# A post-norm transformer layer on eight cores: how sums of squares, second-stage attention and first-stage scores are put in order

### What is the reference?

```python
def layer(x, w_qkv, w_out, w_up, w_down):         # x [8, 4096, 1024], 16 heads of 64
    q, k, v = split_heads(x @ w_qkv)
    s = where(causal, q @ k.T / sqrt(64), -big)
    x = layernorm(x + softmax(s) @ v @ w_out)
    wt = lambda w: sign(w) * (abs(w) > 0.5 * mean(abs(w)))   # ternary weights
    rms = lambda a: a / (sqrt(mean(a * a)) + 1e-8)
    h = gelu(rms(x) @ wt(w_up).T)                 # 4096 wide
    return layernorm(x + rms(h) @ wt(w_down).T)
```

### What was edited?

Three orders change. The sums of squares of q and k of a pair and chunk go together into one use of a work bank, by eight matmuls with two columns, and the bound takes four matmuls that spread them along a row; before, they took three uses. In the first stage the scores of two units are issued back to back, then the filler of both, then the v products of both (the second stage did so before). The second-stage units of chunks 1 to 7 form one list, dealt to the steps in proportion to their filler, where each chunk had two steps of its own. For that, all heads' results go through DRAM, and `acc` and `hsq` share memory with `xn`.

```diff
@@ -37,7 +37,7 @@
 SECOND = [5, 6, 7, 4]
 NQS = 6
 NPB = 5
-BATCH = 1
+BATCH = 2
...
-            work.defer(6, lambda: norm(p, c, "k"))
             yield 2 * MM512
...
-            work.defer(6, lambda: norm(p, c, "q"))
+            work.defer(7, lambda: norm(p, c))
...
-        def norm(p, c, w):
-            n = W_ORDER.index(p)
-            i = 2 * (c % 2) + n if n < 2 else (n * NCH + c) % 4
-            self.prior["norm", p, c] = (i, norm_slot.get(i))
-            take("norm", w, p, c)
-            put("norm", w, p, c)
-            give("norm", w, p, c)
-            norm_of[w] = ("norm", w, p, c)
-            if w == "q":
-                work.defer(4, lambda: bound(p, c, i))
-
-        def bound(p, c, i):
+        def norm(p, c):
+            take("norm", p, c)
+            put("norm", p, c)
+            give("norm", p, c)
+            normed_last[0] = (p, c)
+            work.defer(4, lambda: bound(p, c))
+
+        def bound(p, c):
             take("bound", p, c)
             put("bound", p, c)
             give("bound", p, c)
-            norm_slot[i] = (p, c)
             seen.add(("bias", p, c))
...
                 put("att_out", p, c)
+                outs[c] += 1
+                load_att()
+
+        outs, next_att = [0] * NCH, [0, 0]
+
+        def load_att():
+
+
+            c = next_att[0]
+            if c < NCH and outs[c] == NP and next_att[1] == c:
+                put("load_att", c)
+                next_att[0] += 1
...
-                put("load_att", 0)
...
-                if tt == 3 and c + 1 < NCH:
-                    put("load_att", c + 1)
+                if tt == 3:
+                    next_att[1] += 1
+                    load_att()
...
+        todo = deque(u for c in range(1, NCH)
+                     for u in self.att_units(SECOND, c))
+        filler = [0.0, 0.0] + [
+            32 * MM512 + 16 * MM128 + (s % 2 == 0) * 32 * MM128
+            + (s > 2) * (60 + 128 * MM512) for s in range(2, 16)]
+        share = len(todo) / sum(filler)
+        owed = 0.0
...
             work.add(*gens)
             if s < 16:
-                c = s // 2
-                units = self.att_units(SECOND, c)
-                m = len(units) // 2
-                units = units[:m] if s % 2 == 0 else units[m:]
-                pace = total / len(units)
+                owed += share * filler[s]
+                count = 2 * round(owed / 2) if s < 15 else len(todo)
+                owed -= count
+                units = [todo.popleft() for _ in range(count)]
+                pace = filler[s] / len(units)
                 if s == 2:
                     pace *= 2.0
                 for n in range(0, len(units), 2):
-                    for unit in units[n:n + 2]:
-                        emit_sc(*unit)
-                        if unit[2] == (4 * c + 2,):
-                            load_q(4 * c + SECOND.index(unit[0]) + NQS)
+                    for p, c, js in units[n:n + 2]:
+                        emit_sc(p, c, js)
+                        if js == (4 * c + 2,):
+                            load_q(4 * c + SECOND.index(p) + NQS)
                     work.pull(pace * len(units[n:n + 2]))
                     drain(LAG, 1)
                 work.add(*late)
...
-    att_h = nc.dram_tensor("att_s", [S, 128 * G1], BF16)
+    att_h = nc.dram_tensor("att_s", [S, D], BF16)
...
+    turns = ExitStack()
+    acc = sb(turns, "acc", [128, 512], F32)
+    hsq = sb(turns, "hsq", [128, 512], F32)
+    turns.close()
     xn = sb(two, "xn", [128, 2, D], BF16)
-    acc = sb(two, "acc", [128, 512], F32)
-    hsq = sb(two, "hsq", [128, 512], F32)
...
-                    w.wait_ge(sq_done, n_sq[which, p, c])
+                    p, c = row[1:]
+                    k, n = fill["norm", p, c]
+                    w.wait_ge(const_in, 80)
+                    w.wait_ge(sq_done, n_sq["q", p, c])
                     w.wait_ge(emptied[k], n - 1)
-                    e.matmul(mm[k][:], blk[:], sqb[:, 0 if which == "k" else 1],
-                             start=True, stop=True).then_inc(filled[k], 1)
+
+
+                    for v in range(8):
+                        ins = e.matmul(
+                            mm[k][:, 2 * v:2 * v + 2],
+                            sqb[:, v // 4,
+                                128 * (v % 4):128 * (v % 4) + 128],
+                            bass.AP(blk, 0, [[128, 128], [64, 2]]),
+                            start=True, stop=True)
+                    ins.then_inc(filled[k], 1)
                 elif kind == "bound":
                     p, c = row[1:]
                     k, n = fill["bound", p, c]
-                    w.wait_ge(nrb_done, n_bias[p, c])
+                    col = p * NCH + c
+                    w.wait_ge(kx_done, n_kx[p, c])
                     w.wait_ge(emptied[k], n - 1)
-                    i = prior["norm", p, c][0]
-                    e.matmul(mm[k][:, 0:1], o64[:], nrb[:, i, 0:1], start=True,
-                             stop=True).then_inc(filled[k], 1)
+                    for v in range(4):
+                        ins = e.matmul(
+                            mm[k][:, 128 * v:128 * v + 128],
+                            bass.AP((kx, qx)[v // 2], 2 * col + v % 2,
+                                    [[128, 128], [0, 128]]),
+                            idn[:], start=True, stop=True)
+                    ins.then_inc(filled[k], 1)
...
-                    e.reduce_max(nrm[:, i, j:j + 1], mm[k][:], axis=AX.X
+
+
+                    links += 1
+                    e.reduce_max(knew[:, c % 2], kq[:, 0], axis=AX.X
+                                 ).then_inc(dve_link, 1)
+                    e.reduce_max(qx[:, col], kq[:, 1], axis=AX.X
                                  ).then_inc(emptied[k], 1)
-                    w.wait_ge(emptied[k], n)
-                    if which == "k":
...
-                                     ).then_inc(nrb_done, 1)
+                        e.tensor_max(kx[:, col], kx[:, col - 1],
+                                     knew[:, c % 2]).then_inc(kx_done, 1)
...
+                    e.reduce_max(m[:, 0:4],
+                                 mm[k][:].rearrange("p (v n) -> p v n", n=128),
+                                 axis=AX.X).then_inc(emptied[k], 1)
+                    w.wait_ge(emptied[k], n)
+                    e.tensor_mul(m[:, 4:6], m[:, 0:2], m[:, 2:4]
+                                 ).then_inc(prod_done, 1)
...
-                    if p < G1:
-                        a = n_ast[p, c]
-                        if a >= 2:
-                            w.wait_ge(*turn(ast_out, a - 2))
-                        dst = bass.AP(ast, 512 * (a % 2),
-                                      [[1024, 128], [64, 2], [128, 4],
-                                       [1, 64]])
-                    else:
-                        if c > 0:
...
-                        dst = bass.AP(atto, 128 * p, [[4 * D, 128], [64, 2],
-                                                      [D, 4], [1, 64]])
+                    a = n_att[p, c] - 1
+                    if a >= 2:
+                        w.wait_ge(*turn(ast_out, a - 2))
+                    dst = bass.AP(ast, 512 * (a % 2),
+                                  [[1024, 128], [64, 2], [128, 4], [1, 64]])
...
+
+                        k, n = fill["sums", i // 2 - 1]
+                        w.wait_ge(filled[k], n)
...
+                    m = mx[:, (n_bias[p, c] - 1) % 4]
+                    w.wait_ge(const_in, 80)
+                    w.wait_ge(prod_done, n_bias[p, c])
+                    e.tensor_tensor(m[:, 6:7], m[:, 4:5], m[:, 5:6], ALU.add
+                                    ).then_inc(pool_link, 1)
+                    w.wait_ge(pool_link, links + 1)
+                    e.tensor_tensor(m[:, 8:9], m[:, 6:7], power(0, 1), ALU.pow
+                                    ).then_inc(pool_link, 1)
+                    w.wait_ge(pool_link, links + 2)
+                    links += 2
+                    e.tensor_scalar(bias[:, col:col + 1], m[:, 8:9],
                                     -0.125 * 1.01, 30.0, ALU.mult, ALU.add
                                     ).then_inc(bias_done, 1)
...
-                    for p in range(G1):
-                        w.wait_ge(*turn(ast_out, n_ast[p, c]))
+                    for p in range(NP):
+                        w.wait_ge(*turn(ast_out, n_att[p, c] - 1))
...
-                        atto[:, :, 0:128 * G1],
+                        atto[:],
```

More of the change, by code:

```diff
@@ L164, in build @@
         seen = set()
-        norm_slot = {}
-        norm_of = {}
+        normed_last = [None]
         slot_end, pair_end = {}, {}
@@ L193, in qkv @@
             yield from gemm("k", p, c)
-            self.prior["sq", "k", p, c] = norm_of.get("k")
+            self.prior["sq", "k", p, c] = normed_last[0]
             put("k_out", p, c)
@@ L198, in qkv @@
             give("k", p, c)
-            work.defer(6, lambda: norm(p, c, "k"))
             yield 2 * MM512
             yield from gemm("q", p, c)
```

(123 more changed lines are left out.)

### What does the profiler show before the change?

One profiled execution on the slowest core, in us unless ns is written; L12 is line 12 of the kernel. 1 busy time (PEld: TensorE's weight loads), 2 busy tenths in 40 slices (PEclk: granted clock), 3 DMA queues, 4 the chain that ended last, 5 costly groups with the idle time before them and its releaser, 6 DMA issues.

```text
span 2255.2 us, 56353 instructions; the slowest of 8 cores (2245.7 to 2255.2 us)
## 1 busy us (share of the span) xinstructions
PE 2117.0 (94%) x21250; PEld 1304.3 (58%) x21250; DVE 1258.4 (56%) x2229; ACT 1330.6 (59%) x1372; POOL 352.6 (16%) x574
## 2 busy tenths in 40 slices
PE   5999989999989888999999999999999999999998
PEld 2555555555555556566656656656565565656665
DVE  2466666788777446555645644545344343434654
ACT  1577777778777774344454465565756667676111
POOL 3222122322222220110110110110101010000110
PEclk9999999999999998999999999999999999999999
DMA  9246464545444523232212313212021221212221
GB/s 155 63 138 172 141 171 143 145 118 144 128 129 122 159 96 126 73 95 97 90 60 97 101 49 97 87 63 97 25 95 43 85 76 58 72 52 77 84 67 55
DMA packets 97320, 222.24 MB, mean 99 GB/s; under 512 B 26016, under 2 KB 48928, under 8 KB 96544
## 3 DMA queue, kind: packets, MB, share of 16 engines
q1 hardware_dynamic: 90240, 201.85, 28.3%
q0 software_dynamic: 6816, 16.78, 4.6%
HBM read 199.71 MB, written 35.67 MB: 104 GB/s over the span
## 4 chain that ended last, share of the span: by engine, by line
PE 78%; ACT 7%; issue 6%; DVE 6%; DMA 2%; DVEq 0%; POOL 0%; ACTq 0%; POOLq 0%; SPq 0%
PE mm L870 19%; PE mm L894 18%; PE sc L787 11%; PE pv L811 10%; PE mm L726 8%; ACT pb L1226 6%; PE mm L843 5%; PE mm L739 4%; PE mm L751 2%; DVE kt L926 1%; DVE vs L960 1%; PE mm L829 1%; PE mm L856 1%; DMA xT<-xt 1%; ACT L1226 1%
## 5 line engine op out<-in xcount | busy, mean ns | idle before, releaser
L1226 ACT ACTIVATE pb<-sc,bias 128x1024 bf16<-128x1024 f32 (+1 forms) x1088 | 1141.8, 1088 | 471.0 <-PE sc L787 457.4
L894 PE MATMUL mm<-wdn,hT 128*128 128x512 fp8e4 x2048 | 485.0, 380 | 0.0
L870 PE MATMUL mm<-xnT,wup 128*128 128x256 bf16 x4096 | 456.1, 273 | 5.0 <-issue 2.1
L870 PEld LDWEIGHTS mm<-xnT,wup 128*128 128x128 fp8e4 x4096 | 398.4, 98 | 55.8 <-issue 9.0
L811 PEld LDWEIGHTS pv<-vs,pb 128*128 128x128 bf16 x8428 | 351.8, 98 | 125.1 <-issue 6.1
L811 PE MATMUL pv<-vs,pb 128*128 128x65 bf16 x8428 | 384.5, 194 | 1.9 <-DVE atto L1039 0.9
L1237 ACT ACTIVATE hT<-mm 128x512 bf16<-128x512 f32 x256 | 152.9, 597 | 346.8 <-PE mm L870 346.6
L894 PEld LDWEIGHTS mm<-wdn,hT 128*128 128x128 bf16 x2048 | 183.8, 98 | 247.6 <-issue 62.9
L726 PE MATMUL mm<-xT,wq 128*128 128x512 bf16 x1024 | 296.0, 388 | 15.5 <-DMA xT<-xt 15.5
L787 PE MATMUL sc<-qt,kt 64*128 64x512 bf16 (+3 forms) x1152 | 210.0, 370 | 0.6 <-ACT pb L1226 0.5
L787 PE MATMUL sc<-qs,kt 64*128 64x512 bf16 (+3 forms) x1144 | 174.0, 365 | 32.6 <-ACT pb L1226 31.9
(11 more groups left out here) (76 smaller groups left out, 1306.0 us busy)
## 6 DMA issues: line engine op xcount, KB each, us to landing
wup<-wup_s SPq DMA_DIRECT2D x128, 512.0 KB, 3.9
wr<-w_up SPq DMA_DIRECT2D x64, 512.0 KB, 4.2
wr<-w_down SPq DMA_DIRECT2D x64, 512.0 KB, 3.9
yb<-x SPq DMA_DIRECT2D x32, 512.0 KB, 3.4
out<-yb SPq DMA_DIRECT2D x32, 512.0 KB, 2.7
xT<-xt POOLq DMA_DIRECT2D x16, 512.0 KB, 35.9
wq<-w_qkv POOLq DMA_DIRECT2D x24, 256.0 KB, 7.8
att_s<-ast SPq DMA_DIRECT2D x32, 128.0 KB, 3.0
```

Source lines behind the costliest of these rows:

```text
L870: ins = e.matmul(mm[k][:, 256 * b:256 * b + 256], wup8[:, (2 * g + b) % 16, ch, :], xnT[:, ch, :], start=(ch == 0), stop=(ch == 7))
L894: ins = e.matmul(mm[k][:], hT[:, fb, 128 * (i % 2):128 * (i % 2) + 128], wdn8[:, fb, 512 * h:512 * h + 512], start=(fb == 0), stop=(fb == ...
L1226: e.activation(pb[:, u % NPB, :, off:512], sc[u % 2][:, :, off:512], AF.Exp, bias=bias[:, col:col + 1], scale=0.125).then_inc(exp_done, 1)
```

### How long did it take before?

| | before |
|---|---|
| time, median of 3 | 2256.27 us |
| profiled execution: own time, span | 2256.72 us, 2255.2 us |
| TensorE busy | 2117.0 us (94%) |
| ScalarE busy | 1330.6 us (59%) |
| VectorE busy | 1258.4 us (56%) |
| ScalarE busy, 400 to 600 us | 159.2 of 200 us |
| exps, 100 to 840 us | 495 of 1114 ns, 32 of 685 ns |
| TensorE idle before norm matmuls (L751) and bound matmuls (L759) | 42.7 us, 23.5 us |

### What happened to the run time?

Change in run time: -2.8%.

| | before | after |
|---|---|---|
| time, median | 2256.2 us | 2194.4 us |
| ratio to before, 95% interval | 1 | 0.9723 (0.970 to 0.9745) |
| span of the profiled execution | 2255.2 us | 2193.8 us |
| first `up` matmul starts (end of the first stage) | 874.1 us | 828.9 us |
| from there to the end | 1381.1 us | 1364.9 us |

The change takes 62 us off: 45 in the first stage, 16 in the second (by the median of the eight cores 45 and 17: 870 to 825 us, and 1381 to 1364 us). Five units of the second stage's attention that stood ahead of the first `up` matmul now stand behind it. Some executions of every kernel here were disturbed on some of the cores and took up to about 290 us longer; the ratios are made without them.

The account below looks back on a forecast made before the run. TensorE was taken to set the pace in both stages, with ScalarE's exp close behind where attention is dense. 2256 us less 56 (36 first stage, bank waits included, and 20 second stage) gave 2200 us, range 2150 to 2248.

Parts of the forecast that it names:

- Paired scores save 0.21 us a pair, limited by exp, and bring 36 us: First stage, about 278 pairs: TensorE saves 0.21 us each, 58 us unbound; exp limits the gain to 0.13 us each, 36 us.
- exp's floor of about 2.6 us a pair: First stage: ScalarE's exp keeps a pair at about 2.6 us or more; lumpy filler settles it near 2.68, from 2.8.
- The other way the pairs could lose: First stage: VectorE's masks and bank copies stuck behind two exps, pairs at 3.0 us, 2292 us in all; no separate chance given.
- A third of 66 us of bank waits goes, 22 us, inside the 36: TensorE's idle time before norm and bound matmuls: 128 uses for 192 save 22 us, counted within the pairs' 36 us.
- Even dealing brings 20 us: Second stage: about 40 units a step instead of 62 late ones cut waits on exp (25.8 us, 1500 to 2050), gaining 20 us.
- The way of all results through DRAM costs nothing: Second stage: the detour through DRAM is finished a step or more ahead, so it costs 0 us.

### Why the prediction came out right, and its steps did not

The time (2194.4 us for 2200 forecast) was met; the parts were not. **The main cause of the measured 62 us is the sums of squares in two work bank uses for three: done alone, they took the kernel from 2256 to 2194.7 us.** Fewer uses and their later place were changed together, so which of the two did it stays open. The other two parts cancel: the even dealing (second-stage units dealt to the steps in proportion to their filler, all results through DRAM) took 26 us more off (2194.7 to 2168.2 us with both), and the paired scores (two first-stage units back to back) put 26 us back (2168.2 to 2194.4 us).

- *Paired scores save 0.21 us a pair, limited by exp, and bring 36 us.* The saving is real where two units stand back to back: two v products and two units of scores take 1.12 us to the next matmul, against 1.34. The sign of the term was wrong. The pairs alone made the kernel before slower, by 1.3% (2288.6 us), and cost 26 us in the changed kernel. The failed step is the overlap: I took exp's floor of about 2.6 us a pair for the only limit and expected a pair to settle at 2.68 us, between it and the 2.8 us of the kernel before. Counted by exps from 100 to 700 us (two to a pair), the pairs alone raised 2.80 us (429 exps) to 2.91 us (412), although the floor left room. And once the bank waits were gone, two single units already ran in 2.60 us (461 exps); with pairs it was 2.67 us (450). The forecast pace was met, then, but the sums of squares brought it, and pairs took a part back.

  Two scores back to back must wait until both exps of the last pair are done, since there are two `sc` buffers, and then exp waits for lumps of filler: without pairs, scores waited 4.7 us on exp in the first stage, with pairs 31.1 us, and ScalarE's idle time ahead of exps, waiting for scores, rose from 101 to 134 us (100 to 700 us). In all, TensorE's busy time in the changed kernel's first stage fell with pairs by an estimated 20 us (735.4 us, against 740.4 us and 15.2 us of gaps where matmul records are missing), not by the 58 us that 0.21 us a pair promised, and its waits grew by 44 us (89 against 45 us). With the first stage's exps off the diagonal cut to half the columns the waits of scores on exp fell to 5.0 us and the first stage became 36 us shorter.
- *The other way the pairs could lose (VectorE's copies and masks held up by two exps).* I gave it as the way to 2292 us, at 3.0 us a pair, with little chance for it. On the kernel before it nearly came (2288.6 us, 2.91 us a pair), and in the changed kernel a part of it happened: with pairs TensorE waited 15.4 us for VectorE to read out the last v products, 1.1 us without, and 9.3 us for k's copy, 2.7 us without. The pairs alone on the kernel before raised the idle time ahead of norm and bound matmuls from 66 to 99 us. That VectorE reaches its copies later because of the masks is not shown: no run took the masks away, and in the changed kernel its idle time ahead of masks, waiting for exps, was hardly longer with pairs (55.6 against 50.5 us in the first 800 us).
- *A third of 66 us of bank waits goes, 22 us, inside the 36.* Mis-sized and put in the wrong place. I scaled the wait by the count of uses. Measured, it fell from 66 to 9 us with the sums of squares changed alone, and the first stage became 69 us shorter (65 us by the median of the eight cores). Waits were not spread evenly over uses: the bound's wait for k's copy fell from 18.5 to 2.7 us, and the waits on copies of q, 23 us, went with the norm that stood behind them. VectorE's shorter work isn't it: with one full bank read of 0.69 us put back per pair and chunk the kernel took 2199.2 us, 4.5 us more, too few to tell from noise. Nor is it TensorE's own time for norms and bounds (59.2 to 57.7 us).
- *Even dealing brings 20 us.* Right in mechanism: the second stage's waits of scores on exp fell from 30.2 to 8.2 us. Measured with its way through DRAM, it brought 26 us, of which about 5 stand in the first stage, where fewer units were left.
- *The way of all results through DRAM costs nothing.* Not measured by itself (the 26 us are net of it), and small only by the grace of the dealing. With the old dealing and results through DRAM the span was 2268.0 us: SyncE, which issues in order, held up weight loads behind the wait for a store, and TensorE waited 40.7 us for them. The changed kernel still waits 5.3 us once, at the last chunk. The Trainium skill ("DMA: Bandwidth & Descriptors", "Queues, rings and completion order") says that SyncE's transfers share one ring on each DMA engine, consumed in ring order. No run here shows that order in the rings; the rows show an earlier thing, that the loads weren't issued until the wait was over.

So the sum was right by luck: a loss of 26 us that I called a gain of 36 stood against a gain of 62 us of which I had counted 22. Without the pairs the kernel took 2168.2 us, a ratio of 0.9602.

### What carries over to other kernels?

When a small matmul waits for its turn in a ring of two banks, price it by the waits ahead of it, by what each is behind, and not by its own time or by the count of uses. Issuing producers in pairs shortens the one engine's work and takes away the slack between the two; here it lost with ScalarE as the second engine 77% busy (kernel before) as well as 82% (bank waits gone), so a floor computed from the second engine's time alone is no forecast of the pace. A part that only sums to the right total isn't understood: run each part alone and the whole without it.

### What did the runs show of the hardware?

A wait of TensorE in the second stage costs more than its length. With the old dealing of units and all results through DRAM, TensorE idled 4.46 us for weights, and in the stretch with that wait the granted clock was 0.83 (busy us of PE, PEld, DVE, ACT and POOL, then clock, DMA share and GB/s):

```profile
1260.00:1270.00 10.00, 6.31 (x46) 5.12 (x47) 3.24 (x5) 1.19 (x2) 0.00 (x0) 0.83 0.71 266
1270.00:1280.00 10.00, 10.00 (x90) 8.28 (x89) 7.84 (x12) 3.72 (x7) 0.00 (x0) 1.00 0.46 152
```

In the changed kernel, the stretch right behind its wait of 5.33 us shows it with TensorE busy throughout:

```profile
2011.00:2021.00 10.00, 10.00 (x76) 8.22 (x75) 4.43 (x7) 2.39 (x4) 0.00 (x0) 0.81 0.41 144
```

Means of 0.83 and 0.81 lie between the two levels, 1.2 and 2.4 GHz (0.5 and 1), so a part of each stretch ran at the lower one. The `up` matmuls around the wait with the old dealing:

```profile
1248.59 10.64 PE L889 MATMUL mm<-xnT,wup 128*128 128x256 bf16 x96 [0.16 <-issue]
...
1263.69 15.46 PE L889 MATMUL mm<-xnT,wup 128*128 128x256 bf16 x128 [4.46 <-DMA wup<-wup_s]
```

At the pace ahead of the wait, 128 would take 14.2 us; so the wait cost an estimated 1.3 us beyond its length. Over the whole kernel the `up` matmuls were busy for 471.4 us, against 459.3 us in the changed kernel, with eight such waits for two. That the slower clock made this difference is likely, but no run isolated it.
